# Group-norm inverse roots on ScalarE and VectorE instead of GpSimd's power, with a new order of steps

## The diff under test

GpSimd's two instructions per inverse root are replaced by three on ScalarE (the partner's sum scaled, the variance, its square root), a reciprocal on VectorE, and four on ScalarE (a Newton step: `inv * (1.5 - 0.5 * var * inv * inv)`). The variance is now divided by the group's size, so the later multiplications by `sqrt(N_GROUP)` go. VectorE's reciprocal of `QS` for the centre bias goes too; ScalarE makes it as `var * QS`. The places of nearly all steps and several delays have new values.

```diff
-            def rstd(t, shuf, own, other, var, var_done, power, pow_done):       # GpSimd
-                wait(pool, shuf, t.count(1, 1))
-                pool.tensor_scalar(s_(t, var), s_(t, own), s_(t, other), EPS * N_GROUP, ALU.add, ALU.add).then_inc(var_done, 1)
-                wait(pool, var_done, t.count(1, 1))
-                pool.tensor_tensor(s_(t, power), s_(t, var), minus_half[:, 0:1], ALU.pow).then_inc(pow_done, 1)
...
+            def root(t, shuf, own, other, part, var, root_, step, done):         # ScalarE
+                act.wait_ge(shuf, t.count(1, 1))
+                acts(s_(t, part), s_(t, other), ACT.Copy, scale=1.0 / N_GROUP, bias=EPS).then_inc(step, 1)
+                act.wait_ge(step, t.count(2, 1))
+                acts(s_(t, var), s_(t, own), ACT.Identity, scale=1.0 / N_GROUP, bias=s_(t, part)).then_inc(step, 1)
+                act.wait_ge(step, t.count(2, 2))
+                acts(s_(t, root_), s_(t, var), ACT.Sqrt).then_inc(done, 1)
+            def inverse_root(t, inv_done, var, inv, fix, out, fix_step):
+                act.wait_ge(inv_done, t.count(1, 1))
+                acts(s_(t, fix), s_(t, var), ACT.Identity, scale=s_(t, inv)).then_inc(fix_step, 1)
+                act.wait_ge(fix_step, t.count(3, 1))
+                acts(s_(t, fix), s_(t, fix), ACT.Identity, scale=s_(t, inv)).then_inc(fix_step, 1)
+                act.wait_ge(fix_step, t.count(3, 2))
+                acts(s_(t, fix), s_(t, fix), ACT.Copy, scale=-0.5, bias=1.5).then_inc(fix_step, 1)
+                act.wait_ge(fix_step, t.count(3, 3))
+                return acts(s_(t, out), s_(t, fix), ACT.Identity, scale=s_(t, inv))
...
             def scales0(t):
-                act.wait_ge(pow0_done, t.count(1, 1))
-                acts(s_(t, R0), s_(t, RP0), ACT.Copy, scale=float(N_GROUP) ** 0.5)
-                acts(s_(t, ZS), s_(t, RP0), ACT.Copy, scale=float(N_GROUP) ** 0.5, bias=1.0).then_inc(r0_step, 1)
-                act.wait_ge(r0_step, t.count(1, 1))
+                inverse_root(t, inv0_done, VAR0, INV0, FIX0, R0, fix0_step).then_inc(r0_step, 1)
+                act.wait_ge(r0_step, t.count(2, 1))
+                acts(s_(t, ZS), s_(t, R0), ACT.Copy, bias=1.0).then_inc(r0_step, 1)
+                act.wait_ge(r0_step, t.count(2, 2))
...
             def q_pass(t):
-                act.wait_ge(pow1_done, t.count(1, 1))
-                acts(s_(t, QS), s_(t, RP1), ACT.Copy, scale=float(N_GROUP) ** 0.5).then_inc(r1_step, 1)
+                inverse_root(t, inv1_done, VARIANCE1, INV1, FIX1, QS, fix1_step).then_inc(r1_step, 1)
...
-                act.wait_ge(inverse_done, t.count(1, 1))
-                acts(s_(t, B4), s_(t, INV1), ACT.Identity, bias=bias[:, 4:5]).then_inc(b4_done, 1)
+                acts(s_(t, B4), s_(t, VARIANCE1), ACT.Identity, scale=s_(t, QS), bias=bias[:, 4:5]).then_inc(b4_done, 1)
...
-            def centre_bias(t):                                                  # VectorE
-                wait(dve, r1_step, t.count(1, 1))
-                v.reciprocal(s_(t, INV1), s_(t, QS)).then_inc(inverse_done, 1)
+            def invert0(t):
+                dve.wait_ge(root0_done, t.count(1, 1))
+                v.reciprocal(s_(t, INV0), s_(t, ROOT0)).then_inc(inv0_done, 1)
+            def invert1(t):
+                dve.wait_ge(root1_done, t.count(1, 1))
+                v.reciprocal(s_(t, INV1), s_(t, ROOT1)).then_inc(inv1_done, 1)
...
 COURSE = {
-    'load': -115, 'sum0': -74, 'mean0': -72, 'sign0': -69, 'square0': -66, 'var0': -63, 'rstd0': -65, 'scales0': -61, 'inv_z': -56, 'ratio': -54,
-    'job0': -56, 'job1': -45, 'job2': -33, 'job3': -26,
-    'sum1': -16, 'mean1': -15, 'square1': -12, 'var1': -11, 'rstd1': -8, 'q0': -11, 'q1': -3, 'inverse': -8,
+    'load': -106, 'sum0': -73, 'mean0': -70, 'sign0': -68, 'square0': -64, 'var0': -62, 'root0': -62, 'invert0': -61, 'scales0': -59, 'inv_z': -57, 'ratio': -55,
+    'job0': -56, 'job1': -43, 'job2': -32, 'job3': -27,
+    'sum1': -20, 'mean1': -19, 'square1': -13, 'var1': -11, 'root1': -10, 'invert1': -10, 'q0': -8, 'q1': -4, 'b4': -1,
 }
...
-EARLY_ADD_DELAY = 14
-MEAN_DELAY = 12
-WIDE_ADD_DELAY = 21
-LATE_ADD_DELAY = 22
+EARLY_ADD_DELAY = 12
+MEAN_DELAY = 13
+WIDE_ADD_DELAY = 19
+LATE_ADD_DELAY = 25
...
-OUT_DELAY = 23
+OUT_DELAY = 27
```

More of the change, by code:

```diff
@@ L59, in preact_involution_kernel @@
         ob = sb("ob", [P, QUARTERS, QP], F32)
-        st = sb("st", [P, RING, 29], F32)
+        st = sb("st", [P, RING, 34], F32)
         prm_rows = sb("prm_rows", [10, P], F32)
@@ L99, in preact_involution_kernel @@
          SGD, NEG_D, S2_SG, NEG_K, NEG_DK, Z_BI) = range(30)
-        SUM0, SH0, NM0, SQ0, SHV0, VAR0, RP0, R0, ZS, ZB, INVZ, RATIO, NEG_ZS, HALF_B = range(14)
-        SUM1, SH1, NM1, SQ1, SHV1, VARIANCE1, RP1, QS, QB, B4, INV1, QS_ZS, MEAN1, CEN1, SUM0_B = range(14, 29)
+        SUM0, SH0, NM0, SQ0, SHV0, VAR0, R0, ZS, ZB, INVZ, RATIO, NEG_ZS, HALF_B = range(13)
+        SUM1, SH1, NM1, SQ1, SHV1, VARIANCE1, QS, QB, B4, QS_ZS, MEAN1, CEN1, SUM0_B = range(13, 26)
+        PART0, ROOT0, INV0, FIX0, PART1, ROOT1, INV1, FIX1 = range(26, 34)
         sums = sb("sums", [P, 2, JOBS], F32)
@@ L128, in preact_involution_kernel @@
         x_loaded = [sem(f"x_loaded{i}") for i in range(X_RING)]
-        sum0_done, nm0_done, sq0_done, var0_done, r0_done = sem("sum0_done"), sem("nm0_done"), sem("sq0_done"), sem("var0_done"), sem("r0_done")
+        sum0_done, nm0_done, sq0_done, r0_done = sem("sum0_done"), sem("nm0_done"), sem("sq0_done"), sem("r0_done")
         signs_done, inv_z_done, ratio_done = sem("signs_done"), sem("inv_z_done"), sem("ratio_done")
-        sum1_done, nm1_done, sq1_done, var1_done, r1_done = sem("sum1_done"), sem("nm1_done"), sem("sq1_done"), sem("var1_done"), sem("r1_done")
+        sum1_done, nm1_done, sq1_done, r1_done = sem("sum1_done"), sem("nm1_done"), sem("sq1_done"), sem("r1_done")
         shuffled = [sem(f"shuffled_{name}") for name in ("mean0", "var0", "mean1", "var1")]
-        pow0_done, pow1_done, r0_step, r1_step = sem("pow0_done"), sem("pow1_done"), sem("r0_step"), sem("r1_step")
+        root0_step, root1_step, root0_done, root1_done = sem("root0_step"), sem("root1_step"), sem("root0_done"), sem("root1_done")
+        inv0_done, inv1_done, fix0_step, fix1_step = sem("inv0_done"), sem("inv1_done"), sem("fix0_step"), sem("fix1_step")
+        r0_step, r1_step = sem("r0_step"), sem("r1_step")
         last_summed, last_added = sem("last_summed"), sem("last_added")
-        q_done, inverse_done, b4_done = sem("q_done"), sem("inverse_done"), sem("b4_done")
+        q_done, b4_done = sem("q_done"), sem("b4_done")
         mirrored = [sem("mirrored0"), sem("mirrored1")]
@@ L360, in _ @@
             pool.tensor_tensor(col[:, RS1:RS2 + 1], col[:, VE1:VE2 + 1], minus_half[:], ALU.pow).then_inc(rs_ready, 1)
-            pool.wait_ge(consts_ready, 1)
-            def s_(t, n):
-                return st[:, t.slot, n:n + 1]
-            def rstd(t, shuf, own, other, var, var_done, power, pow_done):
-                wait(pool, shuf, t.count(1, 1))
-                pool.tensor_scalar(s_(t, var), s_(t, own), s_(t, other), EPS * N_GROUP, ALU.add, ALU.add).then_inc(var_done, 1)
-                wait(pool, var_done, t.count(1, 1))
-                pool.tensor_tensor(s_(t, power), s_(t, var), minus_half[:, 0:1], ALU.pow).then_inc(pow_done, 1)
[L373 to L377, removed]
             def fold(t, qq):
@@ L433, in _ @@
                             what(t, qq)
[L434 to L437, removed]
         @block.tensor
@@ L694, in sign0, with root0, root1 @@
                 acts(signs[:, t.par, 1:1 + H, 1:1 + WD], rows3(xb[:, t.x_slot, :]), ACT.Sign, bias=s_(t, NM0)).then_inc(signs_done, 1)
+            def root(t, shuf, own, other, part, var, root_, step, done):
[14 more added lines that the diff above has]
+                return acts(s_(t, out), s_(t, fix), ACT.Identity, scale=s_(t, inv))
+            def root0(t):
+                root(t, shuffled[1], SQ0, SHV0, PART0, VAR0, ROOT0, root0_step, root0_done)
+            def root1(t):
+                root(t, shuffled[3], SQ1, SHV1, PART1, VARIANCE1, ROOT1, root1_step, root1_done)
             def scales0(t):
-                act.wait_ge(pow0_done, t.count(1, 1))
                 if t.first:
                     act.wait_ge(consts_ready, 1)
-                acts(s_(t, R0), s_(t, RP0), ACT.Copy, scale=float(N_GROUP) ** 0.5)
-                acts(s_(t, ZS), s_(t, RP0), ACT.Copy, scale=float(N_GROUP) ** 0.5, bias=1.0).then_inc(r0_step, 1)
-                act.wait_ge(r0_step, t.count(1, 1))
+                inverse_root(t, inv0_done, VAR0, INV0, FIX0, R0, fix0_step).then_inc(r0_step, 1)
+                act.wait_ge(r0_step, t.count(2, 1))
+                acts(s_(t, ZS), s_(t, R0), ACT.Copy, bias=1.0).then_inc(r0_step, 1)
+                act.wait_ge(r0_step, t.count(2, 2))
                 acts(s_(t, ZB), s_(t, NM0), ACT.Identity, scale=s_(t, R0), bias=c_(Z_BI))
@@ L757, in _ @@
```

(111 more changed lines are left out.)

## The program it belongs to

```python
def _gn(v, G=32, eps=1e-05):
    g = v.reshape(B_, G, C_ // G, H_, W_)
    m = jnp.mean(g, axis=(2, 3, 4), keepdims=True)
    s = jnp.var(g, axis=(2, 3, 4), keepdims=True)
    return ((g - m) / jnp.sqrt(s + eps)).reshape(v.shape)
...
# _L0_conv_ref: sign -> depthwise 3x3 with signed weights -> prelu -> bn
#               -> sign -> pointwise with signed weights -> prelu -> bn, + residual
# _L1_conv_ref: filters = W x + b (9 taps per channel); sum over taps of patches * filters
x = x + _L0_conv_ref(_gn(x), ...)
x = x + _L1_conv_ref(_gn(x), ...)
```

## The kernel as it stood

| what | value |
|---|---|
| device time, median of 3 | 722.55 us |
| profiled execution: span | 720.7 us |
| VectorE busy | 657.6 us (91%) |
| GpSimd busy | 632.8 us (88%) |
| TensorE busy (matmul) | 609.0 us (85%) |
| ScalarE busy | 501.9 us (70%) |
| chain that ended last, by engine | GpSimd 73%, issue 9%, VectorE 8%, ScalarE 5% |
| GpSimd L371 (power), 32 times | 561 / 567 / 578 ns (lowest, median, highest) |
| VectorE L899 (reciprocal of a column), 16 times | 150 / 152 / 164 ns |
| ScalarE function table loads | 1, of 1283 ns |

### One profiled run, no edit

One profiled execution on the slowest core, in us unless ns is written; L12 is line 12 of the kernel. 1 busy time (PEld: TensorE's weight loads), 2 busy tenths in 40 slices (PEclk: granted clock), 3 DMA queues, 4 the chain that ended last, 5 costly groups with the idle time before them and its releaser, 6 DMA issues.

```text
span 720.7 us, 18683 instructions
## 1 busy us (share of the span) xinstructions
PE 609.0 (85%) x8017; PEld 258.6 (36%) x8017; DVE 657.6 (91%) x982; ACT 501.9 (70%) x629; POOL 632.8 (88%) x328
## 2 busy tenths in 40 slices
PE   2649789888888989898998988889888889898897
PEld 1314333333334334343433334333333434342233
DVE  4949889999999999999999999999999999999886
ACT  6967896968678596868869686877859686734110
POOL 2004589999999999999999999999999999999996
PEclk9979999999999999999999999999999999999999
DMA  5247596998999899898989899899989987897984
GB/s 204 84 137 126 109 263 146 208 226 186 255 194 253 186 224 231 163 259 186 265 184 244 194 192 241 186 259 189 252 184 208 225 187 166 190 204 166 200 173 136
DMA packets 34279, 142.10 MB, mean 197 GB/s; under 512 B 3348, under 2 KB 11540, under 8 KB 32276
## 3 DMA queue, kind: packets, MB, share of 16 engines
q0 software_dynamic: 17232, 75.87, 59.1%
q1 hardware_dynamic: 16940, 65.03, 25.4%
q10 hardware_dynamic: 24, 0.00, 0.0%
HBM read 26.03 MB, written 25.69 MB: 72 GB/s over the span
## 4 chain that ended last, share of the span: by engine, by line
POOL 73%; issue 9%; DVE 8%; ACT 5%; PE 2%; DMA 2%; SPq 0%; POOLq 0%; DVEq 0%; ACTq 0%
POOL prod L402 29%; POOL ob L426 13%; POOL prod L415 11%; POOL prod L408 9%; POOL prod L384 7%; DVE prod L939 4%; POOL st L371 2%; ACT unused L601 2%; POOL st L369 1%; PE tap_ps L541 1%; DVE xb L913 1%; DMA xb<-in_x_dram 1%; PE tap_ps L498 1%; ACT ab L601 1%; ACT q L601 1%
## 5 line engine op out<-in xcount | busy, mean ns | idle before, releaser
L939 DVE SCALAR_TENSOR_TENSOR prod<-tap_ps,bias,q 128x784 f32<-128x784 f32 x493 | 485.7, 1025 | 30.0 <-PE tap_ps L498 17.9
L498 PE MATMUL tap_ps<-q,w_t 64*64 64x392 f32 x2304 | 465.1, 502 | 52.1 <-DVE prod L939 26.3
L498 PE MATMUL tap_ps<-mirror,w_t 64*64 64x392 f32 x2304 | 459.9, 502 | 0.0
L498 PEld LDWEIGHTS tap_ps<-q,w_t 64*64 64x64 f32 x2304 | 153.8, 133 | 253.4 <-DVE prod L939 174.4
L402 POOL TENSOR_TENSOR prod<-prod 128x2352 f32<-128x2352 f32 x45 | 233.7, 5194 | 0.0
L601 ACT ACTIVATE ab<-tap_ps,col 128x784 bf16<-128x784 f32 x128 | 120.8, 995 | 50.9 <-PE tap_ps L541 50.3
L541 PE MATMUL tap_ps<-signs,dw_diag 64*64 64x392 bf16 x2304 | 133.1, 335 | 17.0 <-DVE prod L939 12.5
L498 PEld LDWEIGHTS tap_ps<-mirror,w_t 64*64 64x64 f32 x2304 | 139.3, 133 | 0.2 <-issue 0.2
L426 POOL TENSOR_TENSOR ob<-prod 128x784 f32<-128x784 f32 x63 | 132.3, 2100 | 4.5
L541 PEld LDWEIGHTS tap_ps<-signs,dw_diag 64*64 64x64 bf16 x2304 | 70.2, 108 | 105.4 <-issue 54.5
L415 POOL TENSOR_TENSOR prod<-prod 128x784 f32<-128x784 f32 x45 | 104.2, 2315 | 0.0
(11 more groups left out here) (118 smaller groups left out, 335.0 us busy)
## 6 DMA issues: line engine op xcount, KB each, us to landing
prod<-prod POOLq DMA_DIRECT2D x63, 1176.0 KB, 10.2
out_dram<-ob SPq DMA_DIRECT2D x31, 784.0 KB, 5.9
xb<-in_x_dram SPq DMA_DIRECT2D x15, 1568.0 KB, 12.4
mirror<-q SPq DMA_DIRECT2D x64, 203.0 KB, 4.5
xb<-in_x_dram SPq DMA_DIRECT2D x2, 784.0 KB, 5.6
out_dram<-ob SPq DMA_DIRECT2D x2, 392.0 KB, 2.3
prod<-in_L_conv_W_dram SPq DMA_DIRECT2D x1, 288.0 KB
prod<-in_L_conv_pw_weight_dram SPq DMA_DIRECT2D x1, 32.0 KB
```

What stands on the lines that cost most here:

```text
L498: mm = pe.matmul(rows3(tap_ps[to, slot, side, 0:CH]), w_t[own, k, :], moving, start=True, stop=True)
L939: v.scalar_tensor_tensor(place.rearrange("p j (a b) -> p j a b", b=WD), psum.rearrange("p j (a b) -> p j a b", b=WD), s_(t, B4) if k == 4 ...
```

## A guess before measuring

The prediction took GpSimd as the limit before and VectorE after, at about 39.7 us a tile. From 722.5 us it took 17 us of steady gain and added 3 us for the exposed chain: about 708 us, range 700 to 719.

## Measured

Run time stayed within half a per cent, down by 0.31%.

The changed kernel takes 720.51 us (median of 5 runs, 719.78 to 721.33) beside 722.82 us (5 runs) for the kernel before: a ratio of 0.9969, 95% interval 0.9956 to 0.9982. It is faster by 2.3 us (0.3%), where 708 us was forecast, 12.5 us less than measured.

What follows compares the result with a forecast made beforehand.

Steps and rivals of the forecast that it cites:

- the cost at both ends: First tile and before the last: the longer chain, 2.5 us for GpSimd's 1.0, gives back about 3 us.
- The bottleneck: Steady stretch: GpSimd sets the pace at 41.3 us a tile; taking two inverse roots off it saves 2.1 us.
- ScalarE's room: Each tile: ScalarE is busy 31.45 us and gets some 3.5 us more, so it has room.
- The gain per tile: Steady tiles: at most 1.6 us a tile, some 1.2 with small waits; about 17 us over 14 tiles.
- The floor on VectorE: Each tile: VectorE, busy 39.57 us plus one more reciprocal of 0.15 us, becomes the limit at about 39.7 us.
- the waits left over: Steady tiles: VectorE's small waits on other engines cut the gain from at most 1.6 to some 1.2 us a tile.
- The way to a slower end: ScalarE: two table loads per root add 5.1 us a tile, kernel about 738 us; chance of slower 0.13.

## Review

### Why the prediction was wrong

**The main cause.** The new arithmetic makes the later tiles faster, by 11.0 us over 13 tiles, but it makes the first tiles late by 8.5 us, so that 2.3 us remain (722.8 to 720.5 us). With the roots of the first two or three tiles alone back on GpSimd, and everything else as changed, the kernel took 713.5 us (ratio 0.9874 to the kernel before), 7.0 us less than the changed kernel. Both terms of the forecast's sum were off, by about as much: 17 us were forecast for the gain and 11.0 measured, 3 us for the cost at both ends and 8.8 measured.

**The bottleneck was read rightly.** GpSimd set the pace before, and taking its two instructions per root away is what made the tiles faster: with the same load put back on GpSimd a tile took 41.48 us (41.27 before, 40.42 changed) and the kernel 732.3 us. ScalarE's room was read rightly too: about 35 us a tile by the forecast's sum, 34.7 measured.

**The gain per tile was too large.** The prediction took 1.2 us a tile over 14 tiles, 17 us; measured are 0.85 us over 13 tiles, 11.0 us. The floor on VectorE was right: its busy time is 39.51 us in a tile of 40.67. The mis-sized term is the waits left over, taken as 0.4 us and measured as 0.7 us above the forecast floor of 39.7. They stand at the tile's first products, where TensorE waits for the mirror, a copy of `q` that a DMA makes: over the same 13 tiles VectorE waits 8.8 us there, 0.68 us a tile. The copy is slowed by GpSimd's accumulating transfer: it took 3.9 us from issue to landing with the full transfer under way, and 3.0 us where the transfer had been cut to a third (two planes of one quarter left out of the sum) and was over. The Trainium skill, page "DMA: Bandwidth & Descriptors", section "Issuing engines are not separate DMA queues", says that transfers started by different engines run on the same 16 DMA engines and interleave; the 3.9 and 3.0 us agree, the copy being started by SyncE and the accumulating transfer by GpSimd. With the transfer cut a tile took 40.13 us, though that edit also took 0.3 us a tile off GpSimd's issue of the transfer. A shorter chain before `q` does not help in these tiles: without the Newton step a tile took 40.61 us.

**The cost at the start is the step that failed.** The prediction said that the longer chain is "exposed only where nothing overlaps it, in the first tile and before the last: about 3 us given back". It counted the difference of the two chains, 2.5 us against 1.0, about twice. Measured are 8.5 us by the second tile and 0.3 us at the end. In the first tiles the chain is not a detour beside other work. ScalarE's list has the conversions of tile 0 behind it and VectorE's list has 3.4 us of ready sums behind the reciprocal, so each engine stands still for the other, and everything behind them moves. VectorE's first tap product comes 6.6 us late: 3.6 us for the first root, with a table load of 1.28 us in it that was in no term of the sum; 0.5 us at TensorE, whose granted clock fell from 1.00 to 0.50, the lower of its two levels, after it had waited 3.6 us for ScalarE; 1.3 us for signs of the next tile that the new places put ahead; and 1.2 us for the second root. In the second tile it is 8.5 us, as the first root of the third tile, now longer, stands ahead of the second tile's second mean. No single piece gives it back. Loading the root's table first took 0.55 us off the first product, leaving the Newton step out 1.07 us, and the table with another order of two steps 0.25 us; the roots of the first two or three tiles back on GpSimd 4.5 us. With the table first, 0.8 of the 1.37 us gained at ScalarE's conversion were lost again at the next one, where TensorE's granted clock was 0.50.

**The way to a slower end did not come.** The forecast's rival was two table loads per root. The changed kernel's trace has one more load in all, 1.28 us at 23.02 us, and none behind it: the table that came with the square root also served Sign, Square, Relu, Copy and Identity. The Trainium skill, page "ScalarE activation tables: per-element evaluation and per-set limits", section "What a function is on this engine", puts a load of 1283 ns between functions of different sets and none between functions of one set; the trace agrees with 1283 ns and with two loads in the execution. With a square root ahead of everything the execution had a single load.

**The new places were left out of the sum.** At the start the trace shows 1.3 us of theirs, the signs; 2.9 us were left in the second tile with the first tiles' roots back on GpSimd, and how much of the rest is theirs stays open. The steady gain needs places that fit the arithmetic: with those of the kernel before, and the new steps put next to their neighbours, a tile took 42.01 us and the kernel 739.0 us.

### What to carry to other kernels

Taking work off the engine that sets the pace gains only up to the next limit, here VectorE at 39.5 us of 41.3, and what remains below that is decided by waits that were hidden before, here a copy beside a large transfer. A longer chain that is hidden in the steady state is not hidden in the fill of a pipeline, where engines work through one list each and a round trip holds up everything behind it; so the price of the fill has to be read from the start's own rows, step by step. The two can be had apart: the old arithmetic in the first tiles, where GpSimd was idle anyway, and the new one later gave 713.5 us.

### What the runs showed of the hardware

A second function table was loaded once (1283 ns) and then kept for the whole execution, and no load was left beside the first one when the square root was put first. A copy of 203 KB inside the on-chip memory took 3.0 to 3.2 us where the accumulating transfer was over when it was issued or ended soon after, and 3.4 to 4.8 us beside a full one; the share of DMA busy time was 0.94 to 0.96 in the tiles of the changed kernel. A group of 24 of the convolution's matmuls took 1.18 us on TensorE at a granted clock of 1.00, and 2.18 us at 0.50.
